# Windowed attention on eight cores: score matmuls issued in wider pieces, and the odd heads' transposed probabilities copied by VectorE instead of ScalarE

## The chip, the cores and the metric

The kernel runs on the 8 cores of one Trainium2 chip, each core with one of the eight batch entries and the same program. The metric is the device time of the slowest core, in microseconds (us).

## The reference, cut to what matters

A layer norm feeds two branches that are summed onto the input: a linear scan with a projection, and two transformer layers with windowed attention and a gated feed-forward net. The change touches the attention alone. The data are 8 batch entries of 2048 positions of width 1024.

```python
def local_attention(q, k, v):                 # 8 heads of width 64, WINDOW = 512
    bq = q.reshape(b, h, w, WINDOW, d) * QK_SCALE
    bk, bv = (look_around(bk), look_around(bv))     # this window and the one before
    sim = jnp.einsum('bhwid,bhwjd->bhwij', bq, bk)
    mask = (i < j) | (i > j + WINDOW) | (j == -1)   # a band of 513 keys for a query
    sim = jnp.where(mask, -jnp.finfo(sim.dtype).max, sim)
    attn = jax.nn.softmax(sim, axis=-1)
    out = jnp.einsum('bhwij,bhwjd->bhwid', attn, bv)

for l in range(DEPTH):                        # DEPTH = 2
    x = _layer(x, wqkv[l], ...)               # qkv, attention, x + o @ wo, norm, gelu net
```

## The kernel before, in words

The 2048 positions of a core are worked on in two halves of 1024 (h = 0, 1), and in each half both layers (l = 0, 1) run one after the other: `phase_qkv`, `phase_attn`, `phase_wo`, `phase_ln`, `phase_ffn`. So `phase_attn` runs four times. Each run walks over 8 blocks of 128 queries (qc). A block has nkt tiles of 128 keys, at most 5, so its score rows are w = 128 * nkt wide: 128, 256, 384, 512 and then four times 640 in the first half, and 640 in all 8 blocks of the second half (its older keys come from `halo_k`, which holds the end of the first half). So 24 of the 32 blocks are 640 wide, and two each are 128, 256, 384 and 512 wide.

A block has two steps.

*Scores.* For each of 8 heads TensorE writes the scores into one of two regions of `psA` (even and odd heads): one matmul for each key tile, 64 rows deep (`tile_position` (0 or 64, 0)), 128 columns wide, bank by bank; the masks are added by matmuls of the full 128 rows with the identity (`stairb` in bank 0, `triagb` for the last tile). ScalarE takes the exponential into `probs`, with the row sums; VectorE takes reciprocals and scales `probs`, two heads at a time. TensorE may write head hh once the exponential of head hh - 2 is done.

*Values.* For each of 4 pairs of heads (pj): TensorE transposes `probs` of the even head into `psB` bank 0 and of the odd head into bank 1 (events `tp`); the transposed blocks are copied to SBUF, the even head's to `attnT[0]` by VectorE, the odd head's to `attnT[1]` by ScalarE with Identity (events `tev`); TensorE multiplies both with v (events `av`) into banks 2 and 3; VectorE copies the two 64x128 results out (events `oev`). In VectorE's own order the result copies of pair pj - 1 stand ahead of the copy to `attnT[0]` of pair pj. TensorE goes on to the transposes of the next pair right behind the value matmuls.

Every data instruction of VectorE and ScalarE goes through `EngProxy.wrap`, which makes the engine wait for it before it goes on; in the profile they all have line 332. The waits of TensorE are instructions of their own, one for each semaphore (`KB.w`), and a wait that an earlier one of the same engine covers is not issued. Ahead of the value matmuls of a pair stand

```python
                    B.wf(t, "tensor", tev_pred[2 * pj], tev_pred[2 * pj + 1])
```

which before the change are two waits, first on VectorE's semaphore (`sV`), then on ScalarE's (`sS`). The event numbers (`tev_pred`, `oev_pred` and so on) are counted out ahead of the block.

During `phase_attn` of the first half GpSimd's queue also copies the feed-forward weights of that layer to `wpre` as bf16 (`emit_precast`), and `phase_wo` loads `wo` by the same queue once the attention is over.

Of the kernel before, what the change touches and what calls it, by code (L numbers as in the profile page):

```python
# [12 lines left out]
BF16 = mybir.dt.bfloat16  # L13
AF = mybir.ActivationFunctionType
# [1038 lines left out]
def phase_attn(B, h, l):  # L1053
    nc = B.nc

    with nc.Block() as blk:
# [6 lines left out]
        for qc in range(8):  # L1063
            gq = h * 8 + qc
            nkt = min(gq, 4) + 1
            w = nkt * 128
# [6 lines left out]
            sb0 = B.sS.n  # L1073
            exp_pred = [None] * NH
            tev_pred = [None] * NH
            for hh in range(NH):
                exp_pred[hh] = (B.sS, sb0 + hh + 1)
            for pj in range(4):
                tev_pred[2 * pj + 1] = (B.sS, sb0 + 9 + pj)
            nv = B.sV.n  # L1080
# [6 lines left out]
            for pj in range(4):  # L1087
                if pj >= 1:
                    oev_pred[pj - 1] = (B.sV, nv + 2)
                    nv += 2  # L1090
                tev_pred[2 * pj] = (B.sV, nv + 1)
                nv += 1
            oev_pred[3] = (B.sV, nv + 2)
# [13 lines left out]
            def _(t, qc=qc, gq=gq, nkt=nkt, w=w, kt_list=kt_list,  # L1107
# [3 lines left out]
                for hh in range(NH):  # L1111
# [5 lines left out]
                    elif pv["exp"][hh + 6] is not None:  # L1117
# [3 lines left out]
                                   qc * 128:(qc + 1) * 128]  # L1121
                    bank_ops = {}
                    for j in range(nkt):
                        tbk = kt_list[j]
                        if tbk >= h * 8:
                            rhs = B.kp(g_)[sub * 64:sub * 64 + 64,
                                           (tbk - h * 8) * 128:
                                           (tbk - h * 8 + 1) * 128]
                        else:
                            rhs = B.halo_k[l][sub * 64:sub * 64 + 64,  # L1130
                                              g_ * 512 + (tbk - 4) * 128:
                                              g_ * 512 + (tbk - 3) * 128]
                        bank_ops.setdefault((j * 128) // 512, []).append(
                            (j * 128, lhs, rhs, (sub * 64, 0)))
                    if gq >= 4:
# [3 lines left out]
                    for bk in sorted(bank_ops):  # L1139
                        ops = bank_ops[bk]  # L1140
                        for oi, (col, lh, rh, tpos) in enumerate(ops):
                            kw = {}
                            if tpos is not None:
                                kw["tile_position"] = tpos
                            ins = t.matmul(reg[:, col:col + 128], lh, rh,  # L1145
                                           start=(oi == 0),
                                           stop=(oi == len(ops) - 1), **kw)
# [42 lines left out]
            def _(v, qc=qc, gq=gq, nkt=nkt, w=w, exp_pred=exp_pred,  # L1190
# [16 lines left out]
                for pj in range(4):  # L1207
# [11 lines left out]
                    if hh == 0 and pv["oev"][3] is not None:  # L1219
# [3 lines left out]
                        B.psB[:, 0:w // 2].bitcast(BF16)))  # L1223
                    assert ev == tev_pred[hh], (ev, tev_pred[hh])
                B.w(v, "vector", av_pred[3])
                v.tensor_copy(B.odm(3)[0:64, qc * 128:(qc + 1) * 128],
# [7 lines left out]
            def _(sc, qc=qc, w=w, sim_pred=sim_pred, exp_pred=exp_pred,  # L1234
# [3 lines left out]
                for hh in range(NH):  # L1238
# [5 lines left out]
                    assert ev == exp_pred[hh], (ev, exp_pred[hh])  # L1244
                for pj in range(4):
                    hh = 2 * pj + 1
                    B.w(sc, "scalar", tp_pred[hh])
                    if hh >= 2:
                        B.wf(sc, "scalar", oev_pred[hh // 2 - 1])
                    elif pv["oev"][3] is not None:  # L1250
                        B.w(sc, "scalar", pv["oev"][3])
                    ev = B.ev(B.sS, sc.activation(
                        B.attnT[1][:, 0:w],
                        B.psB[:, 512:512 + w // 2].bitcast(BF16), AF.Identity))
                    assert ev == tev_pred[hh], (ev, tev_pred[hh])

# [545 lines left out]
```

How the kernel before makes its waits and increments, by code:

```python
    def w(self, eng, engname, *events, future=False):  # L249
        d = self._waited.setdefault(engname, {})
        need = {}
        for e in events:
            if e is None:
                continue
            sem, n = e
            assert future or n <= sem.n, \
                f"{engname} waits future event ({n} > {sem.n})"
            if n > 0:
                need[sem] = max(need.get(sem, 0), n)
        for sem, n in need.items():
            if d.get(sem, -1) >= n:
                continue
            eng.wait_ge(sem.h, n)
            d[sem] = n
# [66 lines left out]
        def wrap(*a, **kw):  # L331
            ins = f(*a, **kw)
            ins.then_inc(sem.h, 1)
            sem.n += 1
            eng.wait_ge(sem.h, sem.n)
            B._waited.setdefault(name, {})[sem] = sem.n
            B._auto_evs[id(ins)] = (sem, sem.n)
            B._auto_refs.append(ins)
            return ins
# [1365 lines left out]
        @blk.gpsimd  # L1705
# [2 lines left out]
                B.ev(B.sXG, g.dma_start(  # L1708
                    out=B.d_dbg["dbg_q"][gg * 128:(gg + 1) * 128, t0:t0 + H],
                    in_=B.qp(gg)), 16)
                B.ev(B.sXG, g.dma_start(
                    out=B.d_dbg["dbg_k"][gg * 128:(gg + 1) * 128, t0:t0 + H],
                    in_=B.kp(gg)), 16)
            for tb in range(8):
                B.ev(B.sXG, g.dma_start(
                    out=B.d_dbg["dbg_v"][(h * 8 + tb) * 128:(h * 8 + tb + 1) * 128, :],
                    in_=B.vtm(tb)), 16)
            g.wait_ge(B.sXG.h, B.sXG.n)
```

## Time and profile before

| | |
|---|---|
| time, median of 2 runs | 3194.28 us (3188.23 and 3200.32) |
| the profiled execution | 3198.11 us |
| its slowest core (core 7), from first to last instruction | 3195.7 us |
| spans of the eight cores | 3177.7 to 3195.7 us |
| granted TensorE clock, mean of a core | 0.733 to 0.740 |
| TensorE matmuls busy | 2073.3 us (65%) |
| VectorE / ScalarE busy | 1036.9 us (32%) / 684.0 us (21%) |

All times are of core 7. The engines are PE (TensorE's matmuls), PEld (its weight loads), DVE (VectorE), ACT (ScalarE), POOL (GpSimd) and SP (the sync engine). The granted clock is given as a share of 2.4 GHz: 0.50 is the lower level, 1.2 GHz.

### The profile page before, as it was taken

Reading aid. Unit: us, or ns where it says so; the run is one execution under the profiler, and the core shown is the slowest. Engines: PE = TensorE matmul, PEld = TensorE weight load, DVE = VectorE, ACT = ScalarE, POOL = GpSimd, SP = SyncE. Lnnn points to the kernel's source line nnn. Section 1 sums busy time; section 2 is a strip of 40 time slices with the busy share of each in tenths; the row PEclk is TensorE's granted clock in tenths of the full one; section 3 lists DMA queues with packets and bytes.
Section 4 is the critical chain, followed back from the end, with each engine's and each line's share of the span. In section 5 each row is a group of like instructions: output and inputs, shape, how many; then the busy total and the mean of one; then the engine's idle time right before and its main releaser. Section 6 shows DMA issues by size and latency. Waiting matters only on the chain. (4 is left out here: it accounts for less than half of the span.)

```text
span 3195.7 us, 29524 instructions; the slowest of 8 cores (3177.7 to 3195.7 us)
## 1 busy us (share of the span) xinstructions
PE 2073.3 (65%) x10112; PEld 990.1 (31%) x10112; DVE 1036.9 (32%) x1721; ACT 684.0 (21%) x1144; POOL 38.9 (1%) x58
## 2 busy tenths in 40 slices
PE   1056666399875664999213567765997577749992
PEld 1012244144321341444111123432443234414441
DVE  5611533511205435211264133334111243352112
ACT  1021343111012441110021133422110134411100
POOL 0000000000000000000000000000000000000000
PEclk9988555699985556999556765567998855569995
DMA  5142198021230981212522400010212200011224
GB/s 97 48 86 27 18 112 95 27 79 54 61 32 0 111 101 40 66 57 62 171 73 68 63 7 1 1 36 24 73 58 49 26 1 1 1 40 60 64 62 158
DMA packets 128471, 176.61 MB, mean 55 GB/s; under 512 B 48723, under 2 KB 91220, under 8 KB 127108
## 3 DMA queue, kind: packets, MB, share of 16 engines
q0 software_dynamic: 31776, 56.62, 14.5%
q1 hardware_dynamic: 96548, 118.11, 12.5%
q8 instruction: 83, 1.36, 0.2%
q14 instruction: 64, 0.52, 0.1%
HBM read 210.34 MB, written 52.42 MB: 82 GB/s over the span
## 5 line engine op out<-in xcount | busy, mean ns | idle before, releaser
L1555 PE MATMUL psA<-stg,WS 128*128 128x512 bf16 x704 | 270.7, 384 | 94.3 <-PEq L1337 94.3
L332 ACT ACT_TABLE_LOAD x67 | 86.0, 1283 | 997.2 <-DMA b1g<-b 242.1
L1559 PE MATMUL psA<-stg,WS 128*128 128x512 bf16 x704 | 270.4, 384 | 0.0
L1555 PE MATMUL psB<-stg,WS 128*128 128x512 bf16 (+1 forms) x704 | 266.9, 379 | 0.0
L1559 PE MATMUL psB<-stg,WS 128*128 128x512 bf16 (+1 forms) x704 | 266.8, 379 | 0.0
L1576 PE MATMUL psA<-Bb,WS 128*128 128x512 bf16 x1024 | 234.7, 389 | 11.1 <-DVE UN L332 11.1
L1145 PE MATMUL psA<-Bb 64*128 64x128 bf16 x960 | 179.4, 299 | 42.8 <-ACT probs L332 30.5
L332 ACT ACTIVATE probs<-psA 128x640 bf16<-128x640 f32 (+5 forms) x264 | 171.4, 649 | 94.7 <-PE psA L1145 68.6
L850 PE MATMUL psA<-stg,WS 128*128 128x512 bf16 x512 | 135.3, 426 | 54.3 <-DMA WS<-wqkv 44.0
L688 PE MATMUL psA<-UN,WS 128*128 128x512 bf16 x256 | 69.4, 436 | 152.3 <-DVE UN L332 131.7
L1182 PE MATMUL psB<-attnT,Bb 128*64 128x128 bf16 x960 | 79.3, 311 | 119.5 <-ACT attnT L332 66.1
L332 DVE TENSOR_TENSOR UN<-UN 128x1024 bf16<-128x1024 bf16 (+1 forms) x56 | 51.6, 921 | 307.6 <-ACT UN L332 231.6
L1576 PEld LDWEIGHTS psA<-Bb,WS 128*128 128x128 bf16 x1024 | 99.5, 100 | 144.4 <-issue 38.4
L1159 PE MATMUL psB<-identb,probs 128*128 128x128 bf16 x1120 | 143.5, 312 | 0.0
L332 DVE SCALAR_TENSOR_TENSOR u<-psA,b2c,u 128x1024 f32<-128x1024 f32 x32 | 41.1, 1285 | 284.8 <-PE psA L1576 284.8
L332 ACT ACTIVATE attnT<-psB 128x640 bf16<-128x640 bf16 (+4 forms) x128 | 81.7, 638 | 242.1 <-PE psB L1159 194.1
L332 DVE CAST Bb<-psB 64x128 bf16<-64x128 f32 x256 | 73.9, 289 | 182.3 <-PE psB L1182 169.1
L1555 PEld LDWEIGHTS psA<-stg,WS 128*128 128x128 bf16 x704 | 69.6, 99 | 185.6 <-issue 105.1
L332 ACT ACTIVATE UN<-psA 128x1024 bf16<-128x1024 f32 x56 | 57.3, 1024 | 311.1 <-PE psA L964 190.8
L1159 PEld LDWEIGHTS psB<-identb,probs 128*128 128x128 bf16 x1120 | 111.9, 143 | 16.0 <-issue 15.3
L1145 PEld LDWEIGHTS psA<-Bb 64*128 64x128 bf16 x960 | 88.0, 121 | 92.8 <-issue 58.1
L332 DVE SCALAR_TENSOR_TENSOR Bb<-psA,b1a,UN 128x1024 bf16<-128x1024 f32 x32 | 41.1, 1283 | 210.0 <-ACT UN L332 210.0
(119 smaller groups left out, 2556.0 us busy)
## 6 DMA issues: line engine op xcount, KB each, us to landing
WS<-wpre SPq DMA_DIRECT2D x184, 256.0 KB, 2.9
wpre<-w1p POOLq DMA_DIRECT2D x8, 2730.0 KB, 68.8
WS<-wpre SPq DMA_DIRECT2D x96, 224.0 KB
UN<-x SPq DMA_DIRECT2D x32, 512.0 KB, 4.3
WS<-wqkv POOLq DMA_DIRECT2D x24, 512.0 KB, 6.7
wpre<-w2p POOLq DMA_DIRECT2D x4, 2730.0 KB, 142.5
park<-UN SPq DMA_DIRECT2D x16, 512.0 KB, 3.3
Bb<-park SPq DMA_DIRECT2D x16, 512.0 KB
```

Source lines behind the costliest of these rows:

```text
L332: ins = f(*a, **kw)
L688: ins = t.matmul(reg[:, tc * 512:(tc + 1) * 512], B.wsb(ec % 2)[:, kt * 128:(kt + 1) * 128], B.unb(YB + kt * 512, H)[:, tc * 512:(tc + 1) ...
L850: ins = t.matmul(reg[:, tc * 512:(tc + 1) * 512], lhsT(c, kt), B.stg[kt][:, tc * 512:(tc + 1) * 512], start=(kt == 0), stop=(kt == NG - 1))
L1145: ins = t.matmul(reg[:, col:col + 128], lh, rh, start=(oi == 0), stop=(oi == len(ops) - 1), **kw)
L1159: ins = t.transpose(B.psB[:, c0 + j * 64:c0 + (j + 1) * 64].bitcast(BF16), B.probs[:, hh * 640 + j * 128: hh * 640 + (j + 1) * 128], B.ide ...
L1182: ins = t.matmul(av, vs, B.attnT[hh % 2][:, j * 128:(j + 1) * 128], start=(j == 0), stop=(j == nkt - 1), tile_position=(0, sub * 64))
L1555: t.matmul(rA[0:ln, tc * 512:(tc + 1) * 512], wu[:, kt * ln:(kt + 1) * ln], B.stg[kt][:, tc * 512:(tc + 1) * 512], start=(kt == 0), stop=( ...
L1559: ins = t.matmul(rG[0:ln, tc * 512:(tc + 1) * 512], wu[:, 1024 + kt * ln:1024 + (kt + 1) * ln], B.stg[kt][:, tc * 512:(tc + 1) * 512], sta ...
L1576: ins = t.matmul(reg[:, tc * 512:(tc + 1) * 512], wu2[0:ln, j * 128:j * 128 + 128], h2view(B, j)[0:ln, tc * 512:(tc + 1) * 512], start=(j ...
```

## The change

The key tiles of a head that lie side by side in the same source (`kp` or `halo_k`) are joined into one run, and a run is issued as one matmul for as much of it as fits into a bank of 512 columns. Masks and columns stay as they were. Of the first half's blocks those up to 512 wide have one score matmul for a head instead of 1 to 4, the 640 wide ones two instead of 5; in the second half the blocks have 2, 3, 3, 3, 2, 2, 2, 2 instead of 5. The copy to `attnT[1]` moves from ScalarE to VectorE, right behind the copy to `attnT[0]`, ahead of the result copies of the same pair, and the event numbers follow.

```diff
--- before.py
+++ after.py
@@ -1075,8 +1075,6 @@
             tev_pred = [None] * NH
             for hh in range(NH):
                 exp_pred[hh] = (B.sS, sb0 + hh + 1)
-            for pj in range(4):
-                tev_pred[2 * pj + 1] = (B.sS, sb0 + 9 + pj)
             nv = B.sV.n
             norm_pred = [None] * NH
             oev_pred = [None] * 4
@@ -1089,7 +1087,8 @@
                     oev_pred[pj - 1] = (B.sV, nv + 2)
                     nv += 2
                 tev_pred[2 * pj] = (B.sV, nv + 1)
-                nv += 1
+                tev_pred[2 * pj + 1] = (B.sV, nv + 2)
+                nv += 2
             oev_pred[3] = (B.sV, nv + 2)
             sim_pred = [(B.sT, B.sT.n + hh + 1) for hh in range(NH)]
             ntt = B.sT.n + NH
@@ -1119,19 +1118,30 @@
                     reg = simreg(hh)
                     lhs = B.qp(g_)[sub * 64:sub * 64 + 64,
                                    qc * 128:(qc + 1) * 128]
-                    bank_ops = {}
+                    runs = []
                     for j in range(nkt):
                         tbk = kt_list[j]
                         if tbk >= h * 8:
-                            rhs = B.kp(g_)[sub * 64:sub * 64 + 64,
-                                           (tbk - h * 8) * 128:
-                                           (tbk - h * 8 + 1) * 128]
+                            srcid, s0 = 0, (tbk - h * 8) * 128
                         else:
-                            rhs = B.halo_k[l][sub * 64:sub * 64 + 64,
-                                              g_ * 512 + (tbk - 4) * 128:
-                                              g_ * 512 + (tbk - 3) * 128]
-                        bank_ops.setdefault((j * 128) // 512, []).append(
-                            (j * 128, lhs, rhs, (sub * 64, 0)))
+                            srcid, s0 = 1, g_ * 512 + (tbk - 4) * 128
+                        if runs and runs[-1][0] == srcid and \
+                                runs[-1][2] + runs[-1][3] == s0:
+                            runs[-1][3] += 128
+                        else:
+                            runs.append([srcid, j * 128, s0, 128])
+                    bank_ops = {}
+                    for srcid, col, s0, n in runs:
+                        while n > 0:
+                            seg = min(n, 512 - col % 512) if col % 512 else \
+                                min(n, 512)
+                            base = (B.kp(g_) if srcid == 0 else B.halo_k[l])
+                            rhs = base[sub * 64:sub * 64 + 64, s0:s0 + seg]
+                            bank_ops.setdefault(col // 512, []).append(
+                                (col, lhs, rhs, (sub * 64, 0)))
+                            col += seg
+                            s0 += seg
+                            n -= seg
                     if gq >= 4:
                         bank_ops[0].append((0, B.identb[:], B.stairb[:], None))
                     bank_ops[(w - 128) // 512].append(
@@ -1142,7 +1152,9 @@
                             kw = {}
                             if tpos is not None:
                                 kw["tile_position"] = tpos
-                            ins = t.matmul(reg[:, col:col + 128], lh, rh,
+                            ncol = rh.shape[-1] if tpos == (sub * 64, 0) \
+                                else 128
+                            ins = t.matmul(reg[:, col:col + ncol], lh, rh,
                                            start=(oi == 0),
                                            stop=(oi == len(ops) - 1), **kw)
                     ev = B.ev(B.sT, ins)
@@ -1222,6 +1234,11 @@
                         B.attnT[0][:, 0:w],
                         B.psB[:, 0:w // 2].bitcast(BF16)))
                     assert ev == tev_pred[hh], (ev, tev_pred[hh])
+                    B.w(v, "vector", tp_pred[hh + 1])
+                    ev = B.ev(B.sV, v.tensor_copy(
+                        B.attnT[1][:, 0:w],
+                        B.psB[:, 512:512 + w // 2].bitcast(BF16)))
+                    assert ev == tev_pred[hh + 1], (ev, tev_pred[hh + 1])
                 B.w(v, "vector", av_pred[3])
                 v.tensor_copy(B.odm(3)[0:64, qc * 128:(qc + 1) * 128],
                               B.psB[0:64, 1024:1152])
@@ -1242,17 +1259,6 @@
                         B.probs[:, hh * 640:hh * 640 + w], reg[:, 0:w],
                         AF.Exp, accum_out=B.rsum[:, hh:hh + 1]))
                     assert ev == exp_pred[hh], (ev, exp_pred[hh])
-                for pj in range(4):
-                    hh = 2 * pj + 1
-                    B.w(sc, "scalar", tp_pred[hh])
-                    if hh >= 2:
-                        B.wf(sc, "scalar", oev_pred[hh // 2 - 1])
-                    elif pv["oev"][3] is not None:
-                        B.w(sc, "scalar", pv["oev"][3])
-                    ev = B.ev(B.sS, sc.activation(
-                        B.attnT[1][:, 0:w],
-                        B.psB[:, 512:512 + w // 2].bitcast(BF16), AF.Identity))
-                    assert ev == tev_pred[hh], (ev, tev_pred[hh])
 
             prev = {"exp": exp_pred, "tev": tev_pred, "oev": oev_pred}
         B.oev_all = list(prev["oev"])
```

## Rows read from the trace of the kernel before

**Rows 1.** The page: TensorE's granted clock in 40 slices of the span, in tenths.

```profile
PEclk9988555699985556999556765567998855569995
```

**Rows 2.** Stretches by engine: two of four attention runs; the last scores; feed-forward start.

```profile
core 7: us, PE busy (x) PEld busy (x) DVE busy (x) ACT busy (x) POOL busy (x), PEclk, DMA share, GB/s
383.70:542.70 159.00, 106.87 (x816) 66.87 (x816) 58.87 (x192) 70.96 (x168) 3.07 (x6) 0.50 0.95 106
...
2609.40:2797.50 188.10, 137.81 (x1088) 90.39 (x1088) 64.20 (x192) 83.75 (x168) 0.00 (x0) 0.50 0.00 1
...
2683.20:2690.20 7.00, 7.00 (x42) 3.84 (x43) 2.81 (x9) 4.76 (x12) 0.00 (x0) 0.50 0.00 0
...
632.00:640.00 8.00, 7.88 (x31) 3.35 (x32) 0.00 (x0) 0.00 (x0) 0.00 (x0) 0.82 0.00 0
```

**Rows 3.** Timeline (start, length in us), 640 wide: TensorE, one head and the next.

```profile
2684.38 0.29 PE L1145 MATMUL psA<-halok,Bb 64*128 64x128 bf16 x1
...
2684.91 0.29 PE L1145 MATMUL psA<-stairb,identb 128*128 128x128 bf16 x1
...
2685.57 0.10 PEld L1145 LDWEIGHTS psA<-halok,Bb 64*128 64x128 bf16 x1
```

**Rows 4.** Timeline: ScalarE's exponentials of the same block; in brackets, the wait before.

```profile
2682.27 0.70 ACT L332 ACTIVATE probs<-psA 128x640 bf16<-128x640 f32 x1
...
2683.21 0.70 ACT L332 ACTIVATE probs<-psA 128x640 bf16<-128x640 f32 x1
...
2685.74 0.70 ACT L332 ACTIVATE probs<-psA 128x640 bf16<-128x640 f32 x1 [0.41 <-PE psA L1145]
```

**Rows 5.** Timeline, feed-forward start, low clock: two matmuls of 512 columns in a row.

```profile
632.50 0.63 PE L1559 MATMUL psA<-stg,WS 128*128 128x512 bf16 x1
632.93 0.63 PE L1555 MATMUL psA<-stg,WS 128*128 128x512 bf16 x1
```

**Rows 6.** Timeline, 640 wide, a later pair: transposes, results, the two copies, value matmuls.

```profile
2697.11 1.25 PE L1159 MATMUL psB<-identb,probs 128*128 128x128 bf16 x10
2697.28 0.68 DVE L332 CAST Bb<-psB 64x128 bf16<-64x128 f32 x2 [1.58 <-PE psB L1182]
2698.13 0.49 DVE L332 COPY attnT<-psB 128x640 bf16<-128x640 bf16 x1 [0.17 <-DVE Bb L332]
2698.51 0.70 ACT L332 ACTIVATE attnT<-psB 128x640 bf16<-128x640 bf16 x1 [2.22 <-PE psB L1159]
...
2699.36 0.32 PE L1182 MATMUL psB<-attnT,halov 128*64 128x128 bf16 x2 [1.00 <-ACT attnT L332]
```

**Rows 7.** Timeline, 640 wide, first pair of the block: even copy, first value matmuls.

```profile
2692.76 0.49 DVE L332 COPY attnT<-psB 128x640 bf16<-128x640 bf16 x1 [0.17 <-DVE probs L332]
...
2693.50 0.32 PE L1182 MATMUL psB<-attnT,halov 128*64 128x128 bf16 x2 [1.99 <-DVE attnT L332]
```

**Rows 8.** Timeline, later pairs, 128 and 384 wide: even copy, first value matmuls.

```profile
394.83 0.23 DVE L332 COPY attnT<-psB 128x128 bf16<-128x128 bf16 x1 [0.17 <-DVE Bb L332]
395.31 0.32 PE L1182 MATMUL psB<-attnT,Bb 128*64 128x128 bf16 x2 [1.11 <-DVE attnT L332]
...
425.82 0.36 DVE L332 COPY attnT<-psB 128x384 bf16<-128x384 bf16 x1 [0.17 <-DVE Bb L332]
426.44 0.53 PE L1182 MATMUL psB<-attnT,Bb 128*64 128x128 bf16 x6 [0.82 <-ACT attnT L332]
```

**Rows 9.** Timeline, layer 1's qkv stage: TensorE behind VectorE with one wait.

```profile
1009.27 1.28 DVE L332 SCALAR_TENSOR_TENSOR UN<-UN,ks,psB 128x1024 bf16<-128x1024 bf16 x1 [1.96 <-PE psB L939]
...
1010.70 1.01 PE L964 MATMUL psA<-UN,jmatb 128*128 128x512 bf16 x2 [1.53 <-DVE UN L332]
```

**Rows 10.** Costliest groups on the page: ScalarE's table loads (busy, mean ns of one).

```profile
L332 ACT ACT_TABLE_LOAD x67 | 86.0, 1283 | 997.2 <-DMA b1g<-b 242.1
```

**Rows 11.** Timeline, projection behind the attention, first and fourth run: wait for its weights.

```profile
551.23 16.48 PE L1300 MATMUL psA<-Bb,WS 128*128 128x512 bf16 x64 [9.34 <-DMA WS<-wo]
...
2804.76 16.11 PE L1300 MATMUL psA<-Bb,WS 128*128 128x512 bf16 x64 [8.11 <-DMA WS<-wo]
```

## The prediction

> **What bounds the kernel now.** I read the clock row of the page first [rows 1]: the granted clock falls to 0.5 in slices that come back four times, and busy shares of the whole span would hide that. The busy times by stretch show that these are the attention runs [rows 2]: 159.0 us each in the first half, 188.1 us each in the second, together 694 us or 22% of the span. No engine fills them; in the second half's run TensorE is busy 138 of 188 us, VectorE 64, ScalarE 84, and the clock is 0.50 throughout. So the attention is a chain of waits at the low clock, and nothing else in the kernel is touched. I then read the timeline of a 640 wide block, which repeats every 23.3 us.
>
> In the scores TensorE sets the pace. One head takes it from 2684.38 to 2685.57, 1.19 us [rows 3], while ScalarE takes an exponential every 0.94 us when it has its input and else waits 0.41 us for TensorE [rows 4].
>
> In the values the pace is a ring around one pair of heads [rows 6]: transposes start at 2697.11; VectorE copies out the previous pair's results, 2697.28 to 2697.96; it copies the even head 2698.13 to 2698.62; ScalarE copies the odd head 2698.51 to 2699.21; the value matmuls start at 2699.36, 0.15 us behind ScalarE; the next transposes follow them directly. What ends last there is ScalarE's copy, with VectorE 0.59 us ahead. In a block's first pair it is VectorE instead: its even copy ends at 2693.25, the value matmuls start at 2693.50 [rows 7].
>
> **The wider score matmuls.** Over the four runs 1120 score matmuls become 496: in the first half 8 heads x (4 x 1 + 4 x 2) = 96 a run, in the second 8 x (2 + 3 + 3 + 3 + 2 + 2 + 2 + 2) = 152, twice each, where 240 and 320 stood. The columns stay. In the head of [rows 3] four pieces of 128 take 0.53 us to the stair mask, and the three steps behind it (stair, last tile, triangle) 0.66 us, 0.22 us each. So one piece with its change to the next kind costs 0.22 us, and the three further pieces (0.53 - 0.22) / 3 = 0.103 us each. One piece of 512 at the low clock follows the last after 0.43 us [rows 5], that is 0.107 us for 128 columns. The wide form then costs 0.22 + 3 x 0.107 = 0.54 us where 0.53 stood: nothing, with +-0.02 us a head, or +-4 us over 192 heads of 640, as its bounds. The weight loads that go were under the matmuls already, since the pieces follow each other at column speed. The changes of kind, four a head, all stay.
>
> **The copy that moves, later pairs at 640.** VectorE gets a second copy of 0.49 us behind the first; the step from result copy to even copy, with a wait in between, is 0.17 us [rows 6]. The odd copy then runs from 2698.62 + 0.17 = 2698.79 to 2699.28, where ScalarE's ended at 2699.21. The faster copy (0.49 against 0.70 us) is eaten up because it starts 0.28 us later. Next, the hand-over to TensorE. Behind ScalarE it is 0.15 us, behind VectorE 0.25 us [rows 6, 7]. I read the 0.25 as two wait instructions in a row: VectorE's semaphore is asked first, ScalarE's second, so whoever is last on the first pays for both. After the change both copies count on VectorE's semaphore and one wait is left. Behind VectorE with a single wait the trace shows 1010.70 - 1010.55 = 0.15 us [rows 9]. I take 0.15 and keep 0.25 for the bound. The value matmuls start at 2699.43 instead of 2699.36: +0.07 us.
>
> **First pair at 640.** Nothing precedes the odd copy there but the even one: + 0.17 + 0.49, less the 0.10 us of the second wait, is +0.56 us [rows 6, 7]. A block pays 0.56 + 3 x 0.07 = 0.77 us, 24 blocks 18.5 us.
>
> **Narrower blocks.** At 384 the even copy ends at 426.18 and the odd copy would end at 426.18 + 0.17 + 0.36 = 426.71, value matmuls at 426.86 against 426.44: +0.42; first pair 0.17 + 0.36 - 0.10 = 0.43; a block 1.69 us. At 128: 395.06 + 0.17 + 0.23 + 0.15 = 395.61 against 395.31: +0.30 in each of the four pairs, 1.2 us [rows 8]. The mean, 1.4 us, for 8 blocks: 11 us, an estimate for 256 and 512 as well.
>
> **What ScalarE gives back.** Nothing on the path. It stood waiting for transposes 2.22 us ahead of its copy [rows 6], and the next block's first exponential waits for scores. Its table load of 1.28 us ahead of each block stays: 67 loads [rows 10] are one for each scalar function in the code (1 in the setup, 9 in each half ahead of the layers, 12 in each of four layer passes, 8 of them in the attention), whatever the function holds.
>
> **What hides a part.** In the first half the attention runs beside a copy of weights that fills the DMA engines (share 0.95 against 0.00) [rows 2]. Behind it TensorE waits 9.34 us for `wo`, in the second half 8.11 us [rows 11]. If the later end lets that copy run out, 1.2 us comes back in each of two runs at most; I take half, -1.2 us.
>
> **The sum.** 0 + 18.5 + 11 - 1.2 = 28 us on the profiled 3198.1 us gives 3226. That execution was 3.8 us above the median, so 3222 us for the median, 0.9% slower.
>
> On spreading such copies the Trainium skill speaks against this change: "TensorEngine Tiling (Array Packing)", PSUM Bottleneck, says to use both ScalarE and VectorE for moving results out of PSUM. By it alone the ring gets longer wherever VectorE was busy, which is the sign that the rows give.
>
> **The rivals.** *The hand-over stays at 0.25 us.* If it belongs to VectorE and not to the second wait, each of 128 pairs costs 0.10 us more, 12.8 us: 3235 us. For it: only that every VectorE hand-over in the value step shows 0.25. Against it: the 0.15 of [rows 9].
>
> *The scores get faster, and the kernel with them.* Place: the score step of the 24 blocks at 640. Mechanism: uninterrupted pieces of 512 columns bring the granted clock up, as they do at the start of the feed-forward, where the mean over 8 us is already 0.82 [rows 2]. TensorE would then no longer set the pace, ScalarE's 0.94 us would, against 1.19. Over the six later heads that is 6 x 0.25 = 1.5 us a block and 36 us in all: 3194 + 28 - 36 = 3186 us. It decides from 28 / 192 = 0.15 us a head on. Against it: TensorE was busy in 7.00 of 7.00 us of scores and was granted 0.50 [rows 2], the columns in that time do not grow, and the gaps at the changes of kind stay. The Trainium skill, "TensorE: Matmul & The Clock Gate", Part 1, says that sustained matmul activity releases the clock from 1.2 to 2.4 GHz; read plainly, it would have to be released in the scores already, and in this trace it is not.
>
> *The copy's cost is hidden after all.* If VectorE's odd copy is quicker than I think, or the ring has slack that I do not see, only first pairs at 640 and the narrow blocks pay: 24 x 0.56 + 11 - 1 = 23 us, 3218 us. This is inside the first case's own range.
>
> **How the numbers follow.** The forecast with the single wait, own range 3212 to 3231: 0.62, the hidden variant in it. The hand-over of 0.25: 0.2. Faster scores: 0.1. The remaining 0.08 is something unseen that costs more, above 3242. What a measurement of this kernel can tell from no change is about 2%, 64 us. Neither of the first two cases comes near it; a clock that rose in the values too would add at most as much again as in the scores and end near 3150, still within 2%. So faster 0.02, same 0.94, slower 0.04. The range for 8 in 10 goes from 3202, which leaves out the faster scores and leaves 6 us for the spread of the two runs and the bound of the wide matmuls, to 3241.
>
> **What the profile after would show.** A 640 wide block every 24.1 us instead of 23.3. A head in the scores still 1.19 us, with a granted clock of 0.50. Two copies of 0.49 us on VectorE 0.17 us apart, the value matmuls 0.15 us behind the second. ScalarE with 32 table loads in the attention as before, and no copies there. The runs about 167 and 194 us long. The forecast is wrong if a head's scores take less than 1.05 us, if the hand-over is 0.25 us, or if VectorE's copies slow down or speed up when nothing reads the other bank beside them.

## The result: 1.1% slower, and the profile after

| | before | after |
|---|---|---|
| time, median of the runs timed together | 3193.74 us (10 runs) | 3230.44 us (11 runs) |
| lowest of these runs | 3186.29 us | 3220.13 us |
| the profiled execution | 3198.11 us | 3222.8 us |
| its slowest core, from first to last instruction | core 7, 3195.7 us | core 4, 3221.1 us |
| ratio after / before | | 1.0107, 95% interval 1.0089 to 1.0124 |

In 3 of the 10 runs before and 5 of the 11 after, the cores of a die were granted a lower clock and took 1.5% to 6% longer than the fastest; the medians in the table count them, the ratio does not, and without them the medians are 3191.74 and 3225.45 us.

The ratio stands for +34 us (+28 to +40). The forecast was 3222 us with a range of 3202 to 3241 us, within 2% of before. All rows of after are of its core 4.

The page of after, the busy time of the engines and two of the costliest groups. Busy time moved from ScalarE (684.0 before) to VectorE (1036.9 before), TensorE has some less, and the copies of `attnT` are now 256 on one engine. The table loads are the 67 of [rows 10].

```profile
PE 2046.1 (64%) x9366; PEld 934.3 (29%) x9488; DVE 1094.9 (34%) x1849; ACT 602.4 (19%) x1016; POOL 38.9 (1%) x58
...
L332 ACT ACT_TABLE_LOAD x67 | 86.0, 1283 | 1352.2 <-PE psA L1157 379.6
...
L332 DVE COPY attnT<-psB 128x640 bf16<-128x640 bf16 (+4 forms) x256 | 115.2, 450 | 45.6 <-DVE attnT L332 23.2
```

Two of the four attention runs as stretches, against the 188.10 and 159.00 us of [rows 2]: 195.00 and 167.90 us. The granted clock of the stretch is 0.50 as before. Four runs of some 8 us more each are the whole change.

```profile
1946.00:2141.00 195.00, 137.85 (x920) 75.67 (x920) 80.17 (x224) 61.24 (x136) 0.00 (x0) 0.50 0.00 1
372.60:540.50 167.90, 106.69 (x672) 55.79 (x672) 71.66 (x223) 52.72 (x136) 3.08 (x6) 0.50 0.89 101
```

TensorE's timeline in the scores of a 640 wide block (start, length in us). The four pieces of [rows 3] are now one of 128 columns from `halok` and one of 384. A head still goes from 2705.29 to 2706.49, that is 1.20 us where it was 1.19.

```profile
2705.29 0.29 PE L1157 MATMUL psA<-halok,Bb 64*128 64x128 bf16 x1
2705.37 0.52 PE L1157 MATMUL psA<-Bb 64*128 64x384 bf16 x1
...
2706.49 0.29 PE L1157 MATMUL psA<-halok,Bb 64*128 64x128 bf16 x1
```

A later pair of the values, which answers [rows 6]. The second copy runs from 2695.01 to 2695.50, 0.17 us behind the first, and the value matmuls start 0.14 us behind it. From the transposes to the value matmuls it takes 2.32 us (2693.32 to 2695.64) where it took 2.25 (2697.11 to 2699.36).

```profile
2693.32 1.25 PE L1171 MATMUL psB<-identb,probs 128*128 128x128 bf16 x10
2693.49 0.68 DVE L332 CAST Bb<-psB 64x128 bf16<-64x128 f32 x2 [1.00 <-PE psB L1194]
2694.34 0.49 DVE L332 COPY attnT<-psB 128x640 bf16<-128x640 bf16 x1 [0.17 <-DVE Bb L332]
2695.01 0.49 DVE L332 COPY attnT<-psB 128x640 bf16<-128x640 bf16 x1 [0.17 <-DVE attnT L332]
2695.64 0.42 PE L1194 MATMUL psB<-attnT,halov 128*64 128x128 bf16 x4 [1.08 <-DVE attnT L332]
```

The first pair, against [rows 7]: from the start of the even copy to the value matmuls 1.31 us (2712.47 to 2713.78), where it was 0.74 (2692.76 to 2693.50).

```profile
2712.47 0.49 DVE L332 COPY attnT<-psB 128x640 bf16<-128x640 bf16 x1 [0.17 <-DVE probs L332]
2713.14 0.49 DVE L332 COPY attnT<-psB 128x640 bf16<-128x640 bf16 x1 [0.17 <-DVE attnT L332]
2713.78 0.32 PE L1194 MATMUL psB<-attnT,halov 128*64 128x128 bf16 x2 [2.56 <-DVE attnT L332]
```

ScalarE's table loads mark the blocks. An interval of 640 wide blocks, 24.14 us; the next one is 24.50.

```profile
2676.54 1.28 ACT L332 ACT_TABLE_LOAD   x1 [14.12 <-PE psA L1157]
2700.68 1.28 ACT L332 ACT_TABLE_LOAD   x1 [13.77 <-PE psA L1157]
```

The kernel before: 23.34 us, its shortest and most common interval.

```profile
2657.63 1.28 ACT L332 ACT_TABLE_LOAD   x1 [2.17 <-PE psA L1145]
2680.97 1.28 ACT L332 ACT_TABLE_LOAD   x1 [2.17 <-PE psA L1145]
```

The first and the fifth table load of the first run, that is the four blocks of 128 to 512. After: 443.90 - 373.30 = 70.60 us.

```profile
373.30 1.28 ACT L332 ACT_TABLE_LOAD   x1 [4.53 <-PE psA L1157]
...
443.90 1.28 ACT L332 ACT_TABLE_LOAD   x1 [12.72 <-PE psA L1157]
```

The same two of the kernel before: 449.38 - 384.33 = 65.05 us.

```profile
384.33 1.28 ACT L332 ACT_TABLE_LOAD   x1 [4.53 <-PE psA L1145]
...
449.38 1.28 ACT L332 ACT_TABLE_LOAD   x1 [2.06 <-PE psA L1145]
```

The wait for `wo` behind the attention, first and fourth run, against 9.34 and 8.11 us in [rows 11]:

```profile
547.88 15.86 PE L1306 MATMUL psA<-Bb,WS 128*128 128x512 bf16 x62 [7.76 <-DMA WS<-wo]
...
2830.32 16.39 PE L1306 MATMUL psA<-Bb,WS 128*128 128x512 bf16 x62 [9.54 <-DMA WS<-wo]
```

**Where the time went.** From the first score matmul to the first matmul with `wo` the four runs took 167.46 + 166.64 + 194.58 + 195.25 = 723.9 us before and 175.15 + 176.39 + 201.39 + 203.85 = 756.8 us after. In these the waits for `wo` are 33.2 us before and 34.6 after. The attention itself grew by 722.2 - 690.7 = 31.4 us, the waits by 1.4 us, 32.9 us together. The two profiled executions differ by 25 us in span. The other 8 us lie in parts that the change doesn't touch; the slowest cores of the two are different ones. The 32.9 us agree with the ratio.

**What it splits into.** 24 blocks of 640 at 24.13 - 23.34 = 0.79 us each: 19.0 us. Eight narrow blocks: 5.55 us in the first run (70.60 - 65.05) and 5.25 in the second, 10.8 us. That leaves 1.6 us: in both kernels some 640 wide blocks are longer than the usual one, by 1.0 us in sum before and by 2.6 after. (Of either sum 0.24 us is the first block of the two second-half runs, 0.12 us longer in both kernels.) VectorE's timeline shows where most of it lies. Two gaps of after, where the usual one ahead of the same instruction is 0.17 us:

```profile
2673.88 0.49 DVE L332 COPY attnT<-psB 128x640 bf16<-128x640 bf16 x1 [0.52 <-DVE attnT L332]
...
2762.12 0.49 DVE L332 COPY attnT<-psB 128x640 bf16<-128x640 bf16 x1 [0.52 <-DVE attnT L332]
```

Between these two lie 88 us, and half way another such gap ahead of a cast: they come every 44 us, at changing places of the block, in front of instructions whose input had been there.

The kernel before has them too, every 50 us: at 2627.62, 2677.22 and 2727.10. The last one, a cast that waited 2.21 us:

```profile
2727.10 0.68 DVE L332 CAST Bb<-psB 64x128 bf16<-64x128 f32 x2 [2.21 <-PE psB L1182]
```

Counted in the traces, a 640 wide block is 60 instructions of VectorE before and 72 after, its waits included. From one gap to the next there are 128 of them before (50 us) and 127 to 129 after (44 us). So it is the number of instructions that stays the same, and not the time.

### The profile page after: what moved, and what is told of

The parts are those of the page before. It is cut to its first block and busy times, and to the rows that moved or that the text cites. A ratio compares the mean times of both kernels' runs of the same rounds, so it can differ in the third digit from the quotient of the medians.

```text
span 3221.1 us, 27958 instructions; the slowest of 8 cores (3204.0 to 3221.1 us)
## 1 busy us (share of the span) xinstructions
PE 2046.1 (64%) x9366; PEld 934.3 (29%) x9488; DVE 1094.9 (34%) x1849; ACT 602.4 (19%) x1016; POOL 38.9 (1%) x58
## 3 DMA queue, kind: packets, MB, share of 16 engines
q8 instruction: 78, 1.28, 0.2%
## 5 line engine op out<-in xcount | busy, mean ns | idle before, releaser
L332 ACT ACT_TABLE_LOAD x67 | 86.0, 1283 | 1352.2 <-PE psA L1157 379.6
L1565 PE MATMUL psA<-stg,WS 128*128 128x512 bf16 x704 | 271.5, 386 | 97.3 <-PEq L1343 95.9
L1565 PE MATMUL psB<-stg,WS 128*128 128x512 bf16 (+1 forms) x704 | 266.8, 379 | 1.3
L1561 PE MATMUL psA<-stg,WS 128*128 128x512 bf16 x672 | 258.8, 385 | 0.0
L1561 PE MATMUL psB<-stg,WS 128*128 128x512 bf16 (+1 forms) x680 | 257.8, 379 | 0.0
L1157 PE MATMUL psA<-Bb 64*128 64x128 bf16 (+3 forms) x432 | 179.3, 415 | 43.2 <-ACT probs L332 30.7
L850 PE MATMUL psA<-stg,WS 128*128 128x512 bf16 x502 | 129.7, 416 | 57.9 <-DVE stg L332 39.5
L332 DVE COPY attnT<-psB 128x640 bf16<-128x640 bf16 (+4 forms) x256 | 115.2, 450 | 45.6 <-DVE attnT L332 23.2
L939 PE MATMUL psB<-rq,selB 8*128 8x512 f32 x64 | 60.3, 1094 | 73.8 <-DVE rk L332 73.8
```

The lines of the kernel that those rows point to most:

```text
L332: ins = f(*a, **kw)
L850: ins = t.matmul(reg[:, tc * 512:(tc + 1) * 512], lhsT(c, kt), B.stg[kt][:, tc * 512:(tc + 1) * 512], start=(kt == 0), stop=(kt == NG - 1))
L939: ins = t.matmul(bc[:, tc * 512:(tc + 1) * 512], lhs_, srcr[:, tc * 512:(tc + 1) * 512], start=True, stop=True, tile_position=(p0, 0))
L1157: ins = t.matmul(reg[:, col:col + ncol], lh, rh, start=(oi == 0), stop=(oi == len(ops) - 1), **kw)
L1561: t.matmul(rA[0:ln, tc * 512:(tc + 1) * 512], wu[:, kt * ln:(kt + 1) * ln], B.stg[kt][:, tc * 512:(tc + 1) * 512], start=(kt == 0), stop=( ...
L1565: ins = t.matmul(rG[0:ln, tc * 512:(tc + 1) * 512], wu[:, 1024 + kt * ln:1024 + (kt + 1) * ln], B.stg[kt][:, tc * 512:(tc + 1) * 512], sta ...
```

## The experiments

The theory was the prediction's: the wide matmuls are worth nothing, the whole loss is the serial pair of copies, and a hand-over costs 0.15 us with one wait and 0.10 us more for a second wait behind a late one. The rivals: the wide matmuls help or hurt by themselves; the 0.10 us belong to VectorE and not to the wait; the scores could have been faster but for something other than TensorE.

### One half of the change each

First the wide matmuls alone, with the copy left on ScalarE: the diff's parts at lines 1119 and 1142 only.

> The kernel before with the wider score matmuls alone; the odd heads' copy stays on ScalarE. My theory: a head's scores still take 1.19 us at a granted clock of 0.50, the block of 640 stays at 23.3 us, the time is that of before within 4 us (3194). Rival, that the wide matmuls save time which the moved copy then eats: a head under 1.15 us and the kernel 8 us or more faster. Rival, that they are what costs: 3205 us or more.

Measured: ratio 0.9983 (0.9964 to 1.0001). In its trace the table loads of 640 wide blocks are 23.35 us apart, and two heads in TensorE's timeline 1.20 us:

```profile
2684.02 0.29 PE L1158 MATMUL psA<-halok,Bb 64*128 64x128 bf16 x1
...
2685.22 0.29 PE L1158 MATMUL psA<-halok,Bb 64*128 64x128 bf16 x1
```

The attention without its `wo` waits took 691.1 us in its trace, 0.3 us more than before (690.7). Widening is worth nothing here by the trace, and the interval of the time leaves at most 0.4% (12 us) of gain.

Then the move of the copy alone, with matmuls of 128 columns: the other parts of the diff.

> The kernel before with the odd heads' copy on VectorE alone; the score matmuls stay 128 columns wide. My theory: this is the whole of the loss, a ratio to the kernel before as that of the full change (1.0107), blocks of 640 every 24.13 us and some 24.49 us. If the wide matmuls had saved something, this kernel would be slower than the full change by as much.

Measured: ratio 1.0102 (1.0046 to 1.0158), the ratio of the whole change. Its table loads show both intervals of after, 24.49 and 24.14 us:

```profile
2650.08 1.28 ACT L332 ACT_TABLE_LOAD   x1 [13.76 <-PE psA L1144]
2674.57 1.28 ACT L332 ACT_TABLE_LOAD   x1 [14.11 <-PE psA L1144]
2698.71 1.28 ACT L332 ACT_TABLE_LOAD   x1 [13.77 <-PE psA L1144]
```

The attention without its `wo` waits took 722.3 us, where the full change had 722.2. The move is the whole loss.

### What a second wait costs

The kernel before with the two waits ahead of the value matmuls in the other order:

```diff
-                    B.wf(t, "tensor", tev_pred[2 * pj], tev_pred[2 * pj + 1])
+                    B.wf(t, "tensor", tev_pred[2 * pj + 1], tev_pred[2 * pj])
```

> The kernel before with the two waits ahead of a pair's value matmuls in the other order: ScalarE's semaphore first, VectorE's second. By the reading that whoever is late on the first of two waits pays 0.10 us: in a block's first pair, where VectorE is late, the hand-over goes from 0.25 to 0.15 us; in the later pairs of 640 wide blocks, where ScalarE is late, from 0.15 to 0.25 us. A block of 640 gets 3 x 0.10 - 0.10 = 0.2 us longer, 23.5 us. By the rival, that the hand-over belongs to the engine, nothing moves.

A single run (3192.66 us): a block takes 23.55 us, +0.21. Over 24 blocks that is 5 us, which the time of one run can't show; the trace does. The timeline of a first pair (VectorE late) and a later pair (ScalarE late):

```profile
2687.72 0.49 DVE L332 COPY attnT<-psB 128x640 bf16<-128x640 bf16 x1 [0.17 <-DVE probs L332]
...
2688.36 0.32 PE L1182 MATMUL psB<-attnT,halov 128*64 128x128 bf16 x2 [1.89 <-DVE attnT L332]
...
2690.43 0.70 ACT L332 ACTIVATE attnT<-psB 128x640 bf16<-128x640 bf16 x1 [3.11 <-PE psB L1159]
2691.39 0.32 PE L1182 MATMUL psB<-attnT,halov 128*64 128x128 bf16 x2 [1.11 <-ACT attnT L332]
```

The two hand-overs have changed places: behind VectorE 0.15 us (2688.21 to 2688.36), behind ScalarE 0.26 (2691.13 to 2691.39), where [rows 6, 7] had 0.15 behind ScalarE and 0.25 behind VectorE. So the 0.10 us belong to the engine that is asked first when it is late, and one first pair gains 0.10 where three later ones lose it: 3 x 0.10 - 0.10 = 0.20 us a block.

The counterpart on after, a wait on ScalarE's semaphore that is long met, behind the one on VectorE's:

```diff
                     B.wf(t, "tensor", tev_pred[2 * pj], tev_pred[2 * pj + 1])
+                    t.wait_ge(B.sS.h, exp_pred[7][1])
```

> The changed kernel with one wait more on TensorE ahead of each pair's value matmuls, on ScalarE's semaphore and long since met. My theory, that a second wait instruction behind the late one costs 0.10 us whichever engine was late: the hand-over behind VectorE goes from 0.14 to 0.24 us, a block of 640 from 24.13 to 24.5 us, 128 x 0.10 = 13 us over the changed kernel, 3243 us. Rival, that the 0.25 us before the change belonged to something else (ScalarE's copy running beside it): nothing changes, 3230 us.

Measured: ratio 1.0143 (1.0101 to 1.0185), where the whole change had 1.0107 (1.0089 to 1.0124). The intervals overlap, so the time alone doesn't show the added 13 us; the trace does, with a block of 24.58 us instead of 24.13. The hand-over in its timeline, 2700.64 to 2700.89, is 0.25 us:

```profile
2700.15 0.49 DVE L332 COPY attnT<-psB 128x640 bf16<-128x640 bf16 x1 [0.17 <-DVE attnT L332]
...
2700.89 0.43 PE L1195 MATMUL psB<-attnT,halov 128*64 128x128 bf16 x4 [2.66 <-DVE attnT L332]
```

An already met wait behind a late one costs 0.10 to 0.11 us, four times a block. The rival "0.25 belongs to VectorE" falls: after has 0.14, and a wait added brings 0.25 back.

### VectorE's late instructions

After with 14 waits that are long met, ahead of each pair's reciprocal on VectorE, 56 more instructions a block:

```diff
+                    for _ in range(14):
+                        v.wait_ge(B.sV.h, 1)
                     B.wf(v, "vector", exp_pred[2 * pj], exp_pred[2 * pj + 1])
```

> The changed kernel with 14 waits that are long met added to VectorE's stream in front of each pair's reciprocal, 56 a block, where VectorE stands idle for over 1.2 us. In the changed kernel VectorE shows gaps of 0.35 us beyond the normal ones every 44 us, which is 1.8 blocks of about 72 instructions, some 130 instructions. My theory, that they come with the number of instructions VectorE has gone through: now about 128 a block, so a gap in every block of 24 us, all the 640 wide blocks near 24.5 us, some 3 us in all on top. Rival, that they come with time or with DMA traffic: still every 44 us, and blocks of 24.13 and 24.49 us in turn.

A single run. The 640 wide blocks no longer alternate: in the fourth run they are 24.37 or 24.38 us apart, in the third 24.31 or 24.32. The delay sits at the same instruction of each block, the reciprocal of one pair, with 1.49 us of waiting where others wait 1.25:

```profile
2648.08 0.17 DVE L332 RECIPROCAL rcp<-rsum 128x2 f32<-128x2 f32 x1 [1.49 <-ACT probs L332]
...
2672.45 0.17 DVE L332 RECIPROCAL rcp<-rsum 128x2 f32<-128x2 f32 x1 [1.49 <-ACT probs L332]
```

A block now has 128 instructions of VectorE (72 + 56), which is the number that lay between two gaps in both kernels above. Each block has one gap, always at the same place. Over three kernels the gaps are 50, 44 and 24.4 us apart and always 128 instructions, so the cost is tied to their count. A fixed time is out as a rival; and the blocks read here are of the second half, where the DMA share is 0.00 [rows 2]. The size was missed: 24.37 us where 24.5 was expected, since part of the delay falls where VectorE waits anyway. What the engine does in the gap no run shows. The single time, 3255 us, is not that of the gaps: in the narrow blocks the added waits lie on the path, the first four intervals are 17.73, 19.43, 20.71 and 22.58 us where after has 14.69, 16.73, 18.43 and 20.75.

### Who sets the pace in the scores

After without the mask matmuls (the two `append` lines with `stairb` and `triagb`). This kernel leaves the masks out of the scores; its time is read for the pace alone.

> The changed kernel with the two mask matmuls of each head (stair and triangle) left out, so that all score matmuls are 64 rows deep and no change of kind lies between them. If the 0.11 us beyond the columns at each change is what the change of kind costs, a head takes TensorE about 0.65 to 0.75 us instead of 1.19, ScalarE's 0.94 us sets the pace, and a 640 wide block falls from 24.13 to about 22.5 us. If the clock's level comes from the gaps in the scores, the granted clock would leave 0.50 here; I expect 0.50.

A single run: the 640 wide blocks are 21.89 or 22.24 us long, 2.24 below those of after and more than the 1.6 us that were expected. A stretch of its attention, and two heads in TensorE's timeline (core 7):

```profile
2600.00:2760.00 160.00, 90.92 (x736) 54.55 (x734) 72.90 (x204) 53.50 (x119) 0.00 (x0) 0.50 0.00 1
```

```profile
2656.32 0.26 PE L1153 MATMUL psA<-halok,Bb 64*128 64x128 bf16 x1 [0.26 <-ACT probs L332]
...
2657.27 0.26 PE L1153 MATMUL psA<-halok,Bb 64*128 64x128 bf16 x1 [0.25 <-ACT probs L332]
```

TensorE now waits 0.25 us for ScalarE ahead of each head, so its own part is 0.70 us, and a head takes ScalarE's 0.94 to 0.95 us. So up to 0.25 us a head are there to be had in the scores, as the prediction's second rival said, but by taking steps off TensorE, not by joining them. The clock stays at 0.50 in this kernel too.

### The copies the other way round

If what ends last is ScalarE's 0.70 us copy behind the second transposes, the even head (transposed first) should be ScalarE's and the odd head VectorE's. In the kernel before:

```diff
-                tev_pred[2 * pj + 1] = (B.sS, sb0 + 9 + pj)
+                tev_pred[2 * pj] = (B.sS, sb0 + 9 + pj)
...
-                tev_pred[2 * pj] = (B.sV, nv + 1)
+                tev_pred[2 * pj + 1] = (B.sV, nv + 1)
...
-                    B.wf(t, "tensor", tev_pred[2 * pj], tev_pred[2 * pj + 1])
+                    B.wf(t, "tensor", tev_pred[2 * pj + 1], tev_pred[2 * pj])
```

and the two copies themselves exchanged. One wait differs besides: ahead of its copy ScalarE waits for the value matmuls of the pair before, where it waited for VectorE's copies of their results.

> The kernel before with the two copies swapped between the engines: ScalarE copies the even head (transposed first, ready earlier), VectorE the odd head with its faster copy, and TensorE asks ScalarE's semaphore first. In a later pair at 640 the odd head is ready 1.40 us after the transposes start, VectorE's copy ends at 1.89, the value matmuls start at 2.04 instead of 2.25: -0.21 us; first pair -0.10. A block 22.6 us instead of 23.34, 24 blocks -17.5 us, the narrow ones -4: 3173 us for 3194. If VectorE's result copies stood in the way as in the change, nothing would be gained.

Measured: ratio 0.9974 (0.995 to 0.9998), a block 22.89 us. That is about half of what was expected, and the cause is in the edit: the last two lines ask VectorE first, and VectorE is now the late one. The timeline (core 5) shows the hand-over 2699.15 to 2699.44, 0.29 us:

```profile
2698.66 0.49 DVE L332 COPY attnT<-psB 128x640 bf16<-128x640 bf16 x1 [0.50 <-PE psB L1159]
2699.44 0.74 PE L1182 MATMUL psB<-attnT,Bb 128*64 128x128 bf16 x10 [0.89 <-DVE attnT L332]
```

The same with the waits in the order of the kernel before, so that ScalarE's semaphore is asked first and VectorE's last:

> The kernel before with the two copies swapped between the engines, and this time with ScalarE's semaphore asked first, VectorE's second. In the run of e7_swap_copies the order was the other one, so VectorE, last at 640, paid the 0.10 us (hand-over 0.26 to 0.29 us, block 22.89 us instead of 23.33). By the rule of the two waits each of the four hand-overs gets 0.10 us shorter: a block of 640 of 22.5 us, 0.8 us under the kernel before; 24 x 0.8 + 8 x 0.5 = 23 us off, a ratio of 0.993.

Measured: ratio 0.9944 (0.9926 to 0.9961), a block 22.45 us, 0.9 less than before. The hand-over, 2702.16 to 2702.30, is 0.14 us:

```profile
2701.12 0.70 ACT L332 ACTIVATE attnT<-psB 128x640 bf16<-128x640 bf16 x1 [2.70 <-PE psB L1159]
2701.67 0.49 DVE L332 COPY attnT<-psB 128x640 bf16<-128x640 bf16 x1 [0.50 <-PE psB L1159]
2702.30 0.74 PE L1182 MATMUL psB<-attnT,Bb 128*64 128x128 bf16 x10 [0.74 <-DVE attnT L332]
```

ScalarE's copy ends at 2701.82, 0.34 us ahead of VectorE's, and is off the path. With its old wait, for the results that are copied by 2701.17, it would start some 0.2 us later (an estimate from these rows) and still not be last, so the exchange is what gains and not the other wait. Two engines with the faster one on the later head beat both kernels.

### One function of ScalarE for a run

In the kernel before, the 8 ScalarE functions of a run are collected and issued inside one, with the event numbers counted from the run's start:

```diff
-            sb0 = B.sS.n
+            sb0 = s_base + 12 * qc
...
-            @blk.scalar
+            @sc_parts.append
...
+        @blk.scalar
+        def _(sc):
+            for part in sc_parts:
+                part(sc)
```

> The kernel before with ScalarE's work of the 8 blocks of an attention run written as one function instead of 8, the instructions and their order unchanged. By my reading the table load of 1.28 us comes once for each scalar function in the code and lies on the path ahead of a block's first exponential: 39 loads instead of 67, and 28 x 1.2 = 34 us off: 3160 us. Rival: the load is needed at each change between copy and exponential, all 67 stay and the time is 3194.

Measured: ratio 0.9919 (0.9887 to 0.995). Its page has 39 table loads, 28 fewer, seven for each of four runs:

```profile
L332 ACT ACT_TABLE_LOAD x39 | 50.0, 1283 | 946.0 <-DMA b1g<-b 240.7
```

Its timeline has no load ahead of a block's first exponential any more, and these stand 22.18 us apart:

```profile
2609.24 0.70 ACT L332 ACTIVATE probs<-psA 128x640 bf16<-128x640 f32 x1 [2.19 <-PE psA L1147]
...
2631.42 0.70 ACT L332 ACTIVATE probs<-psA 128x640 bf16<-128x640 f32 x1 [2.19 <-PE psA L1147]
```

So a table load had cost a block 23.34 - 22.18 = 1.16 us of its 1.28. The prediction's reading of the loads, one for each function whatever it holds, is right, and they lie on the path. 28 x 1.16 = 32 us are an estimate; 26 us came out (16 to 36), since the two first-half waits for `wo` grew by 9.9 us together, to 12.09 and 15.64.

### Both, and what takes it back

The exchanged copies and one ScalarE function together:

> The kernel of e10_swap_order with ScalarE's work of an attention run in one function as in e8_one_scalar_fn (39 table loads). The two gains lie at different places of a block and should add: 640 wide blocks near 21.35 us, 23 + 33 = 56 us off the kernel before, a ratio of 0.9825. If they don't add, something else sets the start of a block, and the ratio stays near 0.99.

Measured: ratio 0.9881 (0.9861 to 0.9902), -38 us where -56 was expected. The blocks are right, 21.30 us. The rest is in front of the `wo` projection: 19.38, 19.73, 9.27 and 8.90 us of waiting, 24 more than before. GpSimd's and TensorE's rows behind the first run's attention:

```profile
530.38 1.53 POOL L362 DMA_DIRECT2D WS<-wo  x2 [153.19 <-ACTq L1272]
```

```profile
537.21 15.51 PE L1306 MATMUL psA<-Bb,WS 128*128 128x512 bf16 x64 [19.38 <-DMA WS<-wo]
```

The attention is over at 537.21 - 19.38 = 517.8, but GpSimd issues the load at 530.4. The last piece of the copy of the feed-forward weights was issued at 376.7 and took 152.7 us to land, the longest of the six pieces (the view of line 447 in this run):

```profile
DMA to landing us min/median/max: 29.6/93.3/152.7
```

It lands at 529.4, and the load of `wo` goes out 1.0 us later. In the kernel before the same piece, issued at 386.7, landed at 539.7, and the attention ended at 551.23 - 9.34 = 541.9:

```profile
DMA to landing us min/median/max: 30.2/93.4/153.0
```

So the copy was hidden with 2 us to spare. With the shorter attention it is what ends last in the first half.

The same with the wide matmuls on top:

> The kernel of e9_both with the wider score matmuls as well. By my reading they are worth nothing here either, since a head of 640 still takes TensorE 1.19 us at the low clock: the same time as e9_both within 0.2%, blocks of 640 as there. If fewer matmuls had an effect that the slower copy covered up, it would show here.

Measured: ratio 0.9886 (0.9854 to 0.9917), that of the kernel without them. Widening shows no gain at the shorter block either, within some 0.3%.

Last, the loads of `wo` issued on GpSimd's queue at the start of the attention, ahead of the weight copy (`issue_wo_group(g, 0)` and `(g, 1)` moved from `phase_wo` to `phase_attn`):

> The kernel of e9_both with the two loads of wo issued at the start of the attention, ahead of the copy of the feed-forward weights on the same queue, instead of behind the attention. In the run of e9_both TensorE waits for wo 19.38 and 19.73 us in the first half, where the shorter attention no longer covers that copy, and 9.27 and 8.90 us in the second; before the change it waits 9.34, 8.49, 7.25 and 8.11 us. If this is where 15 us of the 56 expected from e9_both went, all four waits fall to about 1 to 2 us and the kernel gets some 50 us faster than e9_both: 3100 us, a ratio of 0.972. Rival: the next stage's loads then wait for the end of that copy instead, and little is gained in the first half: only 15 to 20 us.

Measured: ratio 0.9838 (0.9801 to 0.9874), -52 us. The interval overlaps with that of the kernel without this edit (0.9861 to 0.9902), so that the time alone leaves the gain open; in the traces the four waits ahead of the `wo` projection are 47.5 us in sum where they were 57.3. The first `wo` matmuls of the first and third run:

```profile
537.36 15.17 PE L1310 MATMUL psA<-Bb,WS 128*128 128x512 bf16 x62 [22.67 <-PEq L1056]
...
2102.59 7.71 PE L1310 MATMUL psA<-Bb,WS 128*128 128x512 bf16 x25 [1.71 <-PEq L1056]
```

In the second half the wait falls from 9.3 to 1.7 us. In the first half it doesn't fall: `wo` has been issued at 371.29, and TensorE still starts at 537.4, as without the early load. So it is not `wo` that it waits for there, but the end of the attention's part of the program (L1056), which takes in the copy on GpSimd's queue. The copy's last piece, issued at 375.3, takes 160.8 us here and lands at 536.1, and TensorE starts 1.3 us behind it:

```profile
DMA to landing us min/median/max: 36.9/99.1/160.8
```

The 50 us of the expectation were wrong. Of its rival the place is right, and the gain is smaller than its 15 to 20 us: 10 us by the waits, 14 by the ratios. That the weight copy is what holds up the first half rests on the landings in three kernels; a run without the copy was not made.

## Why the prediction was right, step by step

- **Wide matmuls, 0 us (bounds 4 us either way).** Right: a head takes 1.20 us, and the two kernels that differ by them alone have 0.9983 and 0.9886 against 0.9881. The reason given holds: the pieces had followed each other at column speed.
- **Later pairs, +0.07 us.** Right: 2.32 against 2.25 us. VectorE's second copy ends 2.18 us behind the start of the transposes, where ScalarE's ended 2.10 us behind it: the later start eats up the faster copy, which is the reason given.
- **First pair, +0.56 us.** Measured 0.57.
- **Block at 640, +0.77, 24.1 us.** Measured 0.79, 24.13.
- **Hand-over 0.15 with one wait, 0.25 as the bound.** Measured 0.14. The experiment with the exchanged waits moved the 0.10 us to ScalarE, the one with the added wait put it back on VectorE, so the reading of [rows 6, 7] as two waits in a row is shown and its rival is out.
- **Narrow blocks, 8 x 1.4 = 11 us.** Measured 10.8.
- **Nothing from ScalarE.** Right: 67 table loads, and ScalarE's waits for TensorE only got longer, 14 us ahead of a table load in after, 2.17 before.
- **The `wo` wait, -1.2 us.** This term was mis-sized, and its mechanism was not there. The waits grew by 1.4 us in sum: in the first half by -1.6 and +1.1, in the second by +0.5 and +1.4. In the kernel before, the weight copy had landed at 539.7, 2.2 us ahead of the attention's end and 3.9 ahead of the load of `wo` (543.5), so it took nothing from that load and there was nothing to come back. The term should have been 0. Where the remaining 1.4 us come from no run shows.
- **Not foreseen: VectorE's gaps, 1.6 us.** The blocks beyond the usual length cost 1.0 us before and 2.6 after. The gaps come a little more often after, every 44 us instead of 50, since a block has 72 instructions of VectorE instead of 60. That alone is too little; that more of them fall on the path with two copies in a row is likely, but no run shows it apart.
- **The sum.** 18.5 + 11 - 1.2 = 28 us was forecast, 19.0 + 10.8 + 1.6 + 1.4 = 33 us are in the trace, and the ratio says 34 (28 to 40). The 5 us that the forecast is low are the last two points (2.6 + 1.6) and the size of the block (0.5).
- **The rivals.** The hand-over of 0.25 us, +41 us, was as near to the measured +34 (28 to 40) as the forecast of +28, and yet wrong: it was the trace that told them apart, not the time. The faster scores and a clock that rises are refuted: 0.50 in after and even with the masks gone. What that rival had right is the ceiling, ScalarE's 0.94 us a head. The hidden copy is refuted by the 0.07 us of the later pairs.

The Trainium skill's rule on spreading copies over both engines ("TensorEngine Tiling (Array Packing)", PSUM Bottleneck) names the sign that was measured: 1.0102 when the pair is put on one engine. Which engine takes which copy matters besides, 0.9944 with the other way of spreading them.

## What to carry to other kernels

When a copy is moved to an engine that does it faster, compare when each copy ends, not how long it takes: the 0.49 us copy behind another one ended later than the 0.70 us copy beside it. Give the faster engine the input that comes last, and ask last for the semaphore that comes last. Before a stretch is shortened, look at what runs beside it: here the attention got 59 us shorter and 24 us came back as waits, 21 of them beside a copy of weights that had been just hidden. And matmuls joined into wider ones gain nothing where their pieces already follow each other at column speed.

## What was unexpected of the hardware

- A wait instruction of TensorE that is met already costs 0.10 us if it stands behind one that was late, and nothing that shows if it stands ahead of it: hand-overs of 0.14 to 0.15 us against 0.25 to 0.29. The Trainium skill, "Perfetto Trace Analysis", Identifying Dependency Chains, says that an instruction which waits for several engines may have extra semaphore instructions put ahead of it. Ahead of the value matmuls the waits are such instructions, one for each semaphore, and these hand-overs are what the second one costs.
- ScalarE's table load of 1283 ns comes once for each function of the program, 67 times with 67 functions and 39 times with 39. The eight functions of an attention run use the same exponential and Identity, and joined into one they need one load together. By the Trainium skill, "ScalarE: Activation LUTs", What ACT_TABLE_LOAD costs, a load takes about 1283 ns, and the trace agrees; on the path it was worth 1.16 us a block.
- Steps between 64-row score matmuls and 128-row mask matmuls cost 0.22 us for 128 columns, where pieces of one kind take 0.10 us [rows 3], and taking two such steps out of a head brought TensorE from 1.20 below ScalarE's 0.94 us.
- VectorE starts an instruction 0.24 to 0.35 us late after every 128 of its instructions, waits included: every 50 us of the attention before, every 44 us after, every 24.4 us in the padded kernel. The count decides; what the engine does then stays open.
